# Seams between three stages of a fused RWKV mix and mixture-of-experts kernel

## What was changed

Six edits, all at the start, at the two seams and at the last expert. (1) VectorE clears `zeros` before it prepares the mix weights, not after. (2) The tile `xm` moves out of `time_mix` and two thirds of it become `w2_raw`, so w2 of expert 0 is asked for in `time_mix`, when stage a of the last chunk is done; later experts' w2 use the same place. (3) The rows of expert 0 are loaded in two transfers, of 256 rows and of the rest, and TensorE turns the first 256 after the first transfer. (4) ScalarE runs one small Gelu after the first expert's weights are split, which loads the function's table there. (5) VectorE makes the low part of expert 0's w2 before it takes the turned rows, not after. (6) For expert 31 VectorE, and not GpSimd, multiplies by the routing weight.

```diff
--- before.py
+++ after.py
@@ -24,6 +24,7 @@
 
 P = 128
 BATCH = 2
+CHUNK = 512
 LN_EPS = 1e-5
 
 ROW_AT, WEIGHTS_AT, EXPERTS_AT, FIELDS = 0, 1, 3, 5
@@ -63,11 +64,17 @@
 
         b1_rows = keep_sb("b1_rows", [P, E * b1.shape[1] // (P * P), P], F32)
         w1_raw = keep_sb("w1_raw", [P, C // P, w1.shape[2]], F32)
-        b1_loaded, w1_loaded = (whole.enter_context(nc.semaphore(name)) for name in ("b1_loaded", "w1_loaded"))
+        xm = keep_sb("xm", [P, 3, C // P, CHUNK], F32)
+        w2_raw = xm[:, 0:2].rearrange("p a h t -> p (a h t)").rearrange("p (k c) -> p k c", c=C)
+        b1_loaded, w1_loaded, w2_loaded = (whole.enter_context(nc.semaphore(name))
+                                           for name in ("b1_loaded", "w1_loaded", "w2_loaded"))
 
         def load_w1(sp, e):
             sp.dma_start(w1_raw[:], w1[bass.ds(e, 1)].rearrange("e (k p) f -> p (e k) f", p=P)
                          ).then_inc(w1_loaded, 16)
+
+        def load_w2(sp, e):
+            sp.dma_start(w2_raw, w2[bass.ds(e, 1)].rearrange("e (k p) c -> p (e k) c", p=P)).then_inc(w2_loaded, 16)
 
         def first_loads(sp):
             sp.dma_start(b1_rows[:], b1.rearrange("e (f p) -> (e f) p", p=P).rearrange("(r q) p -> q r p", q=P)
@@ -76,8 +83,9 @@
 
         time_mix(nc, x_rows, sums, xe_dram, maa_x, maa_w, maa_k, maa_v, maa_r, maa_w1, maa_w2, decay,
                  decay_w1, decay_w2, faaaa, W_r, W_k, W_v, W_o, ln_g, ln_b, gate_w, gate_b, ident,
-                 first_loads)
-        experts(nc, xe_dram, sums, w2, b2, ident, b1_rows, b1_loaded, w1_raw, w1_loaded, load_w1)
+                 xm, first_loads, load_w2)
+        experts(nc, xe_dram, sums, w2, b2, ident, b1_rows, b1_loaded, w1_raw, w1_loaded, load_w1,
+                w2_raw, w2_loaded, load_w2)
         last_norm(nc, sums, out_rows)
 
 
@@ -93,7 +101,7 @@
 
 def time_mix(nc, x_rows, sums, xe_dram, maa_x, maa_w, maa_k, maa_v, maa_r, maa_w1, maa_w2, decay,
              decay_w1, decay_w2, faaaa, W_r, W_k, W_v, W_o, ln_g, ln_b, gate_w, gate_b, ident,
-             first_loads):
+             xm, first_loads, load_w2):
     NTOK, C = x_rows.shape
     H, HS = faaaa.shape
     MIX, DMIX, _ = maa_w2.shape
@@ -101,7 +109,7 @@
     E = gate_w.shape[1]
     NH = C // P
     HPH = P // HS
-    TC = 512
+    TC = CHUNK
     NCHUNK = NTOK // TC
     CPB = NCHUNK // BATCH
     TPC = TC // P
@@ -165,7 +173,6 @@
         x_tok = sb("x_tok", [P, TPC, C])
         xT = sb("xT", [P, NH, TC + 1])
         xx = sb("xx", [P, NH, TC])
-        xm = sb("xm", [P, 3, NH, TC])
         e_raw = sb("e_raw", [P, TC])
         hid_parts = sb("hid_parts", [P, 2, TC], F32R)
         hid_w = sb("hid_w", [DDEC, TC])
@@ -427,6 +434,9 @@
             chunk_io(NCHUNK - 3, 1, True, True)
             chunk_io(NCHUNK - 2, 0, True, True, False)
             first_loads(sp)
+
+            sp.wait_ge(a_full, stage_value(NCHUNK - 1, NA, NA))
+            load_w2(sp, 0)
             chunk_io(NCHUNK - 1, 1, False, True)
             sp.wait_ge(c_drained, stage_value(NCHUNK - 1, NCF, 0))
             sp.dma_start(x_res[:], x_rows[NTOK - TC:NTOK, :]
@@ -717,6 +727,8 @@
             nc.vector.memset(half_col[:], 0.5).then_inc(s_const, 1)
             nc.vector.memset(w2_sb[:].bitcast(F32), 0.0).then_inc(w2_cleared, 1)
 
+            nc.vector.memset(zeros, 0.0).then_inc(s_zero, 1)
+
             dve.wait_ge(s_early, 16 * 3)
             for h in range(NH):
                 nc.vector.tensor_scalar(w1_before[:, h, :], w1_sb[:, h, :], mu_x[:, h:h + 1], None, ALU.mult
@@ -731,8 +743,6 @@
             for f, rows in enumerate(blocks):
                 nc.vector.tensor_tensor(w2_sb[rows, 1, f, :], w2_raw[rows], w2_sb[rows, 0, f, :].bitcast(F32),
                                         ALU.subtract).then_inc(w2_set, 1)
-            nc.vector.memset(zeros, 0.0).then_inc(s_zero, 1)
-
             dve.wait_ge(pool_const, PICK_AT)
             nc.vector.tensor_copy(pick_v[:], pick_raw).then_inc(pick_set, 1)
             def late_constants():
@@ -1348,7 +1358,8 @@
             pool.wait_ge(scattered, 16 * 2 * TPC * NCHUNK)
 
 
-def experts(nc, xe_dram, sums, w2, b2, ident, b1_rows, b1_loaded, w1_raw, w1_loaded, load_w1):
+def experts(nc, xe_dram, sums, w2, b2, ident, b1_rows, b1_loaded, w1_raw, w1_loaded, load_w1,
+            w2_raw, w2_loaded, load_w2):
 
     E, F, C = w2.shape
     CAP = xe_dram.shape[0] // E
@@ -1389,7 +1400,6 @@
         b1T = sb("b1T", [P, E, FC])
 
 
-        w2_raw = sb("w2_raw", [P, FC, C])
         w1_parts = sb("w1_parts", [P, 2, 2, KC, F], F32R)
         w2_parts = sb("w2_parts", [P, 2, 2, FC, C], F32R)
         b2_sb = sb("b2_sb", [P, 2, C])
@@ -1406,6 +1416,7 @@
         h_full = sb("h_full", [P, 2, 2 * HC])
         h_parts = sb("h_parts", [P, 2, FC, 2 * HC], F32R)
         ye = sb("ye", [P, 2, TILES, C])
+        gelu_ready = sb("gelu_ready", [P, 1])
         turn = psum("turn", [P, 2, 512])
         up = psum("up", [P, 2, 2, 512])
         down = psum("down", [P, 2, 2, C])
@@ -1413,7 +1424,8 @@
         b1_turned = sem("b1_turned")
         b1_kept = sem("b1_kept")
         x_loaded = [sem(f"xe_loaded{p}") for p in range(2)]
-        w2_loaded = sem("w2_loaded")
+        first_rows = sem("first_rows")
+        last_summed = sem("last_summed")
         b2_loaded = [sem(f"b2_loaded{p}") for p in range(2)]
         w1_high = sem("w1_high")
         w2_high = sem("w2_high")
@@ -1433,6 +1445,7 @@
         turn_kept = sem("turn_kept")
         up_done = sem("up_done")
         gelu_done = sem("gelu_done")
+        gelu_loaded = sem("gelu_loaded")
         down_done = sem("down_done")
         y_started = sem("y_started")
         y_kept = sem("y_kept")
@@ -1446,13 +1459,20 @@
                 wait_from(sp, turned, stage_value(e, NTURN, -NTURN))
                 wait_from(sp, slots_read, stage_value(e, NSLOT_STEPS, -NSLOT_STEPS))
                 at = e * CAP
-                sp.dma_start(xe[:, par, 0:FULL, :], xe_dram[bass.ds(at, FULL * P), :]
-                             .rearrange("(t p) c -> p t c", p=P)).then_inc(x_loaded[par], 16)
+                if isinstance(e, int) and e == 0:
+                    sp.dma_start(xe[:, 0, 0:2, :], xe_dram[0:2 * P, :].rearrange("(t p) c -> p t c", p=P)
+                                 ).then_inc(first_rows, 16)
+                    sp.dma_start(xe[:, 0, 2:FULL, :], xe_dram[2 * P:FULL * P, :]
+                                 .rearrange("(t p) c -> p t c", p=P)).then_inc(x_loaded[0], 16)
+                else:
+                    sp.dma_start(xe[:, par, 0:FULL, :], xe_dram[bass.ds(at, FULL * P), :]
+                                 .rearrange("(t p) c -> p t c", p=P)).then_inc(x_loaded[par], 16)
                 sp.dma_start(xe[0:REST, par, FULL, :], xe_dram[bass.ds(at + FULL * P, REST), :]
                              ).then_inc(x_loaded[par], 16)
                 wait_from(sp, y_kept, stage_value(e, TILES, -TILES))
                 if isinstance(e, int) and e == 0:
 
+                    sp.wait_ge(first_rows, 16)
                     sp.wait_ge(x_loaded[0], 32)
                 sp.dma_start(b2_sb[:, par], b2[bass.ds(e, 1)].rearrange("e c -> (e c)").partition_broadcast(P)
                              ).then_inc(b2_loaded[par], 16)
@@ -1460,9 +1480,8 @@
                 if not (isinstance(e, int) and e == 0):
                     sp.wait_ge(w1_low, stage_value(e, KC, 0))
                     load_w1(sp, e)
-                wait_from(sp, w2_low, stage_value(e, 2, 0))
-                sp.dma_start(w2_raw[:], w2[bass.ds(e, 1)].rearrange("e (k p) c -> p (e k) c", p=P)
-                             ).then_inc(w2_loaded, 16)
+                    sp.wait_ge(w2_low, stage_value(e, 2, 0))
+                    load_w2(sp, e)
 
             sp.wait_ge(fields_cleared, 1)
             load(0, 0)
@@ -1489,7 +1508,12 @@
             last.then_inc(b1_turned, 1)
 
             def turn_x(e, par, n):
-                if n == 0:
+                if isinstance(e, int) and e == 0:
+                    if n == 0:
+                        pe.wait_ge(first_rows, 16)
+                    else:
+                        pe.wait_ge(x_loaded[0], 32)
+                elif n == 0:
                     pe.wait_ge(x_loaded[par], stage_value(e - par, 16, 32))
                 t0, t1 = TURNS[n]
                 bank = turn[:, (par * NTURN + n) % 2, :]
@@ -1573,6 +1597,7 @@
                     high_parts(e + 1, 1 - par)
 
             high_parts(0, 0)
+            act.activation(gelu_ready[:], ident[:, 0:1], ACT.Gelu).then_inc(gelu_loaded, 1)
             expert_pairs(act, body)
 
         @block.gpsimd
@@ -1589,10 +1614,11 @@
                     pool.wait_ge(y_kept, stage_value(e, TILES, t + 1))
                     if t == 0:
                         pool.wait_ge(slots_read, stage_value(e, NSLOT_STEPS, NSLOT_STEPS))
-                    pool.tensor_tensor(ye[0:m, par, t, :], ye[0:m, par, t, :],
-                                       weight[0:m, par, t:t + 1].to_broadcast([m, C]), ALU.mult
```

(26 more changed lines are left out.)

## The computation

```python
x = layernorm(x + rwkv_mix(x))          # token shift, five projections, decay
#   S = w_t * S + k_t v_t^T;  y_t = r_t (S + u k_t v_t^T)   for every token, 16 heads of 16
x = layernorm(x + experts(x))
#   logits = x @ gate_w + gate_b; top 2 of 32 experts, softmax weights
#   each expert takes at most CAP = 615 rows (tokens * 2 / 32 * 1.2), the rest are dropped
#   he = gelu(xe @ w1 + b1)              # 256 -> 1024
#   ye = he @ w2 + b2                    # 1024 -> 256
#   y  = sum over the two experts of weight * ye
```

## Where the time went without the edit

| | |
|---|---|
| median of three executions | 2292.96 us (2291.9 to 2294.53) |
| span of the profiled execution | 2290.2 us |
| PE (TensorE) busy | 1911.8 us, 83% |
| DVE (VectorE) busy | 1816.3 us, 79% |
| POOL (GpSimd) busy | 1377.6 us, 60% |
| ACT (ScalarE) busy | 1089.8 us, 48% |
| `time_mix` ends, first work of `experts` | 1281.2 us, 1285.2 us |
| last indirect add issued, first load of `last_norm` | 2229.5 us, 2236.9 us |

### One profiled run, no edit

How to read it: one execution, slowest core, us unless ns; L and a number is a source line. 1 busy time by engine, 2 the same in 40 slices (tenths; PEclk the granted TensorE clock), 3 DMA queues, 4 the chain that set the end, 5 groups by cost and what they waited for, 6 DMA issues and landing times. The chain is left out here.

```text
span 2290.2 us, 30789 instructions
## 1 busy us (share of the span) xinstructions
PE 1911.8 (83%) x9894; PEld 1324.9 (58%) x9894; DVE 1816.3 (79%) x3065; ACT 1089.8 (48%) x2114; POOL 1377.6 (60%) x947
## 2 busy tenths in 40 slices
PE   6887778778877887788866499999999999999980
PEld 2333433333333433334323399999999999999970
DVE  3999999999999999999996466666666666666645
ACT  2244454445543554445432355555555555555536
POOL 4767778778877787778774144444444444444440
PEclk9999999999999899999976699999999999999995
DMA  8831211121112111211110355454544554555427
GB/s 213 215 72 47 65 29 56 47 65 37 47 46 62 42 48 35 62 51 36 40 53 30 102 124 123 122 122 120 122 122 116 121 121 120 119 123 120 119 51 294
DMA packets 160587, 209.28 MB, mean 91 GB/s; under 512 B 12813, under 2 KB 136113, under 8 KB 160497
## 3 DMA queue, kind: packets, MB, share of 16 engines
q1 hardware_dynamic: 106160, 143.07, 21.3%
q0 software_dynamic: 28672, 34.78, 8.9%
q10 hardware_dynamic: 25664, 30.35, 4.9%
HBM read 118.65 MB, written 75.53 MB: 85 GB/s over the span
## 5 line engine op out<-in xcount | busy, mean ns | idle before, releaser
L884 DVE TENSOR_TENSOR_SCAN S<-wT,S,vb 128x512 f32<-128x512 f32 x512 | 624.6, 1261 | 0.0
L1277 POOL TENSOR_TENSOR prod<-S,rT 128x2048 f32<-128x2048 f32 x128 | 536.5, 4198 | 137.2 <-DVE S L884 136.6
L1517 PE MATMUL up<-x_parts,w_parts 128*128 128x308 f32 x3072 | 464.0, 307 | 1.5 <-DVE x_parts L1630 1.5
L1532 PE MATMUL down<-w_parts,h_parts 128*128 128x512 f32 (+1 forms) x1280 | 452.6, 396 | 0.0
L1517 PEld LDWEIGHTS up<-x_parts,w_parts 128*128 128x128 f32 x3072 | 439.1, 189 | 4.2 <-issue 1.8
L1592 POOL TENSOR_TENSOR ye<-ye,weight 128x256 f32<-128x256 f32 (+1 forms) x160 | 197.9, 1237 | 383.7 <-DVE ye L1686 383.7
L1570 ACT ACTIVATE h_full<-up,b_now 128x616 f32<-128x616 f32 x256 | 198.8, 777 | 420.8 <-PE up L1517 409.3
L1600 POOL DMA_INDIRECT sums<-ye,sum_at x160 | 283.5, 1772 | 147.3 <-POOL ye L1592 136.0
L1673 DVE TENSOR_TENSOR h_parts<-h_full,h_parts 128x616 fp32r<-128x616 f32 x256 | 206.7, 808 | 192.6 <-ACT h_parts L1570 192.3
L1535 PE MATMUL down<-w_parts,h_parts 128*128 128x256 f32 (+1 forms) x1280 | 357.4, 279 | 0.0
L877 DVE TENSOR_TENSOR vb<-vb,kT 128x512 f32<-128x512 f32 x512 | 327.5, 685 | 22.9 <-PE vb L609 22.8
(11 more groups left out here) (229 smaller groups left out, 2671.4 us busy)
## 6 DMA issues: line engine op xcount, KB each, us to landing
w_raw<-in_L_ffn_w_dram SPq DMA_DIRECT2D x64, 1024.0 KB, 8.1
expert_in_rows<-y_tok ACTq DMA_DIRECT2D x30, 652.5 KB, 9.3
xe<-expert_in_rows SPq DMA_DIRECT2D x32, 522.0 KB
v_stack<-v_parts SPq DMA_DIRECT2D x64, 256.0 KB, 4.5
x_tok<-in_L_attn_x_dram SPq DMA_DIRECT2D x16, 512.0 KB, 3.8
x_res<-in_L_attn_x_dram SPq DMA_DIRECT2D x16, 512.0 KB, 3.8
rows<-sums SPq DMA_DIRECT2D x16, 512.0 KB, 6.5
out_dram<-rows ACTq DMA_DIRECT2D x16, 512.0 KB, 4.7
```

Source lines behind the costliest of these rows:

```text
L884: dve.tensor_tensor_scan(line[:, 1:TC + 1], wT[:, par, half, :], vb[:, p % 2, g, :], line[:, 0:1], ALU.mult, ALU.add).then_inc(scanned, 1)
L1277: pool.tensor_tensor(prod[:, q % 2], S[:, q % RING, :, 0:TC], rT[:, par, half, None, :].to_broadcast([P, QUAD, TC]), ALU.mult).then_inc(pr ...
L1517: last = pe.matmul(up[:, f % 2, half, 0:HC], w1_parts[:, par, wp, k, f * P:(f + 1) * P], x_parts[:, par, xp, k, half * HC:(half + 1) * HC] ...
L1532: pe.matmul(down[0:m, (par * TILES + t) % 2, :, :], h_parts[:, 0, f, t * P:t * P + m], w2_parts[:, par, :, f, :], start=f == 0, stop=False)
```

## Measured

The kernel needs nearly the same time, 0.4% less.

The changed kernel takes 2283.67 us (median of five, 2281.4 to 2284.81), the kernel before 2291.9 us (median of five, 2291.43 to 2294.53): ratio 0.996, 95% interval 0.9948 to 0.9972. The two profiled executions lie 10.5 us apart in span: the changed kernel's is the fastest of its five, the one before is its median. So the medians' 8.2 us is the better figure for the whole, and the traces are for its division.

A forecast was written before the change was run, and what follows sets the result against it. It took one chain of waits, with no engine full, to set the time at three places; 3.9 + 4.0 + 2.4 = 10.3 us off 2292.96 gave about 2282.7 us, between 2279.0 and 2287.8.

The forecast's parts named there:

- The start: Kernel start: ScalarE's 4.59 us wait before copying the second half of x goes; mix product and scan start 3.9 us sooner.
- The first expert: Experts' start: w2 loaded during the last chunk lets expert 1's rows land near 1302.6, not 1306.55; 4.0 us saved.
- a second wait at the same place: Experts' start: ScalarE's Gelu waits for the w2 split and a 1.28 us table load; done by 1302.6 after the change.
- The up products begun sooner: First expert on TensorE: 256 rows in their own transfer start up products 1.3 us sooner, at 1297.3, first 5.06 us long.
- The last expert: Last sum to last indirect add, 3.18 us: VectorE product of about 0.5 us and handoff replace it; 2.4 us saved.
- The rival: Last chunk's residual load queues behind early w2, sooner fills delay first chunk's small transfers: 2296 us; chance of slower 0.02.

## Review

### Why the prediction was right

The forecast was 2282.7 us, 10.3 us faster, from three separate chains; 2283.67 us was measured, 8.2 us faster by the medians. Direction and range held. The main cause is that three short chains, each with a wait that nothing overlapped, were cut: ScalarE's 4.59 us behind a transfer that waited for cleared rows, TensorE's wait for expert 1's rows (2.86 us before, 1.36 after), and the 3.18 us from the last sum to the last indirect add (1.60 after). Done alone, the clearing gave 2.7 us, the first expert's edits 3.6 and the last expert's 1.9 by the medians. Each of these is uncertain by some 2 us either way, so that they add up to just 8.2 is partly luck. In the trace of the changed kernel the three stretches give 5.9, 2.9 and 1.6 us; that execution was the fastest of five. All three chains were named rightly and all three terms were mis-sized, the first too small and the other two too large, so part of the nearness of the sum is luck too.

Below, "the block's first work" is GpSimd's first instruction in the experts' block, and an "up group" is a row of 24 products by w1; expert 1's rows are turned between the first and the second.

**The start, put at 3.9 us.** The claim was that ScalarE, held 4.59 us by a fill that waits for cleared rows, keeps the first mix product and so the first scan back. Right, and the mechanism is shown: with the clearing left where it was and only the fill asked for one slot later (still at 13.02 us), the first mix product started at 9.69 us instead of 14.48, and the kernel took 2287.72 us beside 2292.75. The term was somewhat small, since it took 0.6 us off for issuing the fill, which in fact ran beside ScalarE's first copy (8.26 and 8.25 us): in seven profiled executions with the clearing moved the first mix product started at 9.73 to 10.16 us, 4.3 to 4.8 us sooner than in three with it in its old place. The first scan of six of the seven is at 50.8 to 51.3 us, that of the forecast's own kernel at 49.99, and that of the three at 54.7 to 55.7, so the gain there is 4.3 us on average, and the changed kernel's 5.25 is the luck of one execution. How much of it reaches the end in one execution varies more than that: the recurrence takes 1229 to 1230 us from first scan to the experts in ten profiled executions and 1234 in one.

**The first expert, put at 4.0 us.** The claim was that expert 1's rows, freed of the 1 MB of w2 ahead of them, land 8 us after they are asked for and no longer hold TensorE much beyond its first products. The early w2 does matter: with w2 late again and VectorE's old order, TensorE waited 4.22 us for those rows instead of 1.36, and the second up group started 22.7 us after the block's first work instead of 19.55. But the saving up to that group was 2.3 us, not 4.0. The step that failed is the landing: 10.1 us from the request, not 8.

The forecast took the 8 us from expert 0's rows without asking what they consist of. Of these 8 us about 4 are 103 rows, moved at some 20 GB/s by a single transfer engine (6.6% of 16 busy) while the others stood idle. Split into 96 and 7 rows, all of expert 0's rows were there after 4.1 us, TensorE did not wait for expert 1's at all, and the kernel took 2281.0 us beside 2292.63: a ratio of 0.995, where the changed kernel's own is 0.996 and the intervals overlap. So the 103 rows are why the wait was still there. Why the landing took 1.7 us more for expert 1 (10.1 us) than for expert 0 (8.4 us), whose rows have the same 103, is not shown. Expert 1's 2 MB of weights behind the rows account for half a microsecond: held back until the rows had landed, the rows still took 9.6 us. Two loads of b2 in the same queue are what remains as a candidate, and no run took them away.

The Trainium skill has the rule behind this in "DMA: Bandwidth & Descriptors", section "Why a DMA increments its semaphore by 16 and not by 1": a transfer asked for from the sync engine's queue is spread over the largest number of engines, up to 16, that divides the slowest dimension of both its sides. 103 is prime, so it gets one engine; 96 gets 16. The trace agrees, with 6.6% for the first and a landing after 4.1 us for the second.

The forecast named a second wait at the same place, ScalarE's Gelu behind the split of w2 and a table load, and the trace of the kernel before bears it out. Gelu had read the first products at 1307.03 us, 0.48 us after expert 1's rows had landed, and the second up group started at 1307.09. By these rows (an estimate) sooner rows alone would have given 0.1 us at most. The early w2 takes away both waits. What the early table load is worth by itself is not shown, as no run undid it alone.

**The order on VectorE.** The forecast gave the swap of w2's low part and the turned rows no price. In the changed kernel it has none: w2 was there early, and expert 0's last rows came at 1287.85 us, after VectorE had done with w2 at 1286.27. With w2 late and the new order kept, TensorE waited 10.64 us for a turned row and the kernel took 2292.22 us beside 2292.75, as slow as before. So the swap is safe only together with the early load. And where the 103 rows were split and expert 0's rows were there after 4.1 us, TensorE waited 3.08 us for VectorE, which still stood at w2: with faster rows the old order may be the better one, which no run tried.

**The up products begun sooner.** The forecast said 1.3 us sooner and 5.06 us long. They began 1.45 us sooner against the block's first work (11.97 and 13.42 us) but took 5.81 us, since TensorE's clock was at its lower level, 1.2 GHz (granted clock 0.50), for a larger part of them. Windows of the first up group of the kernel before, the changed one and the one with the 103 rows split (us; busy time of PE, PEld, DVE, ACT, POOL; granted clock, DMA share, GB/s):

```profile
1298.60:1303.70 5.10, 5.06 (x24) 4.83 (x24) 1.92 (x2) 2.01 (x2) 0.00 (x0) 0.69 1.00 282
```

```profile
1291.30:1297.10 5.80, 5.75 (x24) 5.50 (x24) 0.80 (x1) 1.45 (x3) 0.00 (x0) 0.59 0.84 244
```

```profile
1292.00:1298.40 6.40, 6.37 (x26) 6.40 (x27) 0.80 (x1) 1.44 (x2) 0.00 (x0) 0.53 0.79 287
```

In these three, the earlier the 24 products begin, the lower the mean granted clock (0.69, 0.59, 0.53) and the longer they take. A mean of 0.69 over 5.1 us is 1.9 us at full clock and the rest at half, so the clock rose at about 1301.8; the same sum gives 1296.1 and 1298.0 for the other two, 16.5 to 16.8 us after the block's first work in all three. In nine of the eleven profiled executions the clock rose 16.2 to 16.8 us after it. The exceptions are one whose up products began only 22.5 us into the block (26.9 us) and one whose up products began at 13.4 us, as before the change, and whose clock yet rose only at 19.4 us, so that its group took 6.37 us. In the usual case, then, half of what is won by starting sooner goes back. In the changed kernel that cost nothing, since the group ended 1.36 us before expert 1's rows landed.

**The last expert, put at 2.4 us.** GpSimd's product is replaced, as said, but the term took product and handoff for 0.8 us together. The trace has 1.60 us from VectorE's last sum to the last indirect add: 0.35 for the product, 1.2 between it and the add (0.85 at the four tiles before it, and the profile shows nothing that GpSimd waited for in the excess); the handoff alone is more than the forecast had for both. With this edit alone it was 1.60 us again, against 3.18: 1.6 us saved.

**The rival did not come.** The residual load of the last chunk was said to queue behind the early w2. It was asked for at 1163.36 us, 6.7 us after w2 at 1156.66, and w2 had landed by then (5.9 us from issue to landing); before, the residual load was asked for at 1169.20. It moved with the rest by 5.8 us, and so did the recurrence around it. Nor did sooner fills visibly delay the first chunk: from first mix product to first scan it is 40.3 to 41.3 us in seven profiled executions with the clearing moved and 40.3 to 41.2 in three with it in its old place.

**What stays open.** In three of six profiled executions in which w2 stood ahead of expert 1's rows and TensorE then waited for these, the group after the wait took 5.2 to 5.4 us instead of 3.7 (a mean granted clock of 0.67 over the one of 5.20 us); in none of the four with an early w2 was it so. A part of the gain may be a penalty that the change avoids; ten executions do not settle it. It matters for the clearing done alone, whose profiled executions both had the slow group: 1.5 us of its gain were lost there. The Trainium skill describes such a fall in "TensorE: Matmul & The Clock Gate", section "HAM oscillation — how this bites in real kernels": a wait for data brings the clock down and the next products start slow. Here TensorE had stood 4.22, 3.24 and 1.44 us in the slow cases and 3.12, 2.90 and 2.86 us in those that kept their clock, so the length of the wait alone does not tell them apart.

### What to carry to other kernels

At a seam, follow the one chain that runs there and price every wait in it by what its transfer consists of: a small remainder beside a large body can be the slower of the two, so look at how many transfer engines are busy while everything waits. Look also for the wait that ends just before the last one, since it caps what the cure of the last one gives. An in-order engine that also issues transfers should not reach a transfer that must wait before the copy that others need; asking one slot later did at least as much here as making the data sooner (5.0 us against 2.7, each alone). Two edits that lean on each other, here an early load and the order of its consumer, must be undone together or the experiment measures their quarrel.

### What the runs showed of the hardware that was not expected

- A transfer of 103 rows of 1044 bytes ran at some 20 GB/s with 6.6% of 16 transfer engines busy; in parts of 96 and 7 rows TensorE's wait for these rows fell from 4.28 to 0.27 us.
- TensorE's clock was at its lower level, 1.2 GHz, until 16.5 to 16.8 us after the experts' block began, whether the up products began 10.5, 12.0 or 13.4 us into it; one execution of eleven broke this, with products from 13.4 us on and a rise at 19.4 us.
- After waits of 1.44, 3.24 and 4.22 us TensorE's next 24 products took 5.19 to 5.37 us, after waits of 2.86, 2.90 and 3.12 us 3.66 to 3.68 us.
- The indirect add of the last expert started 0.85 us after the product it waits for at the first four tiles and 1.2 us after it at the fifth, with the product on VectorE; with the product on GpSimd the 1.2 us stood at the fourth tile (1.18) and the fifth had 0.88.
